# Interleaving the first expert bank's sorted blocks with the last first-layer products of a mixture-of-experts tail

### What does this kernel compute?

```python
def _bank_residual(x2, Wr, br, W1, b1, W2, b2):
    probs = softmax(x2 @ Wr + br)
    expert = argmax(probs, axis=-1)
    gate = take_along_axis(probs, expert[:, None], axis=-1)[:, 0]
    oneh = one_hot(expert, e)
    pos = (cumsum(oneh, axis=0) * oneh).sum(-1) - 1
    keep = pos < CAP
    slot = expert * CAP + minimum(pos, CAP - 1)
    buf = zeros((e * CAP, d)).at[slot].add(where(keep[:, None], x2, 0.0)).reshape(e, CAP, d)
    h = gelu(einsum('ecd,edf->ecf', buf, W1) + b1[:, None, :])
    out = einsum('ecf,efd->ecd', h, W2) + b2[:, None, :]
    y = out.reshape(e * CAP, d)[slot]
    return y * (gate * keep)[:, None]

y = gelu(x2 @ Ws1 + bs1) @ Ws2 + bs2                       # shared
y = y + _bank_residual(x2, Wr_sp, br_sp, W1_sp, b1_sp, W2_sp, b2_sp)
y = y + _bank_residual(x2, Wr_fq, br_fq, W1_fq, b1_fq, W2_fq, b2_fq)
x = x + y
```

### What was edited?

The order of the work is changed, not its amount. Bank 0's scatter is cut into one step for each 125 nodes and put between the weight units on GpSimd, and the weight units are reordered (bank 1's W1 ahead of most of bank 1's W2; the shared weights between them). On TensorE two of bank 0's block products now follow each of the first-layer products 15 to 18, with the transposes ahead of them; the remaining four follow product 19, then the shared MLP's first layer, then bank 1's transposes and blocks, and last the bias products and the shared second-layer products. One rotation of five PSUM banks (`TURN`, `bank_free`) serves all of these products. VectorE and ScalarE follow the same order. SyncE issues `read_back(0)` among the loads of the weight units, and `read_back(1)` after all of bank 0's block stores (before: after eight of them). GpSimd's gather of bank 0 also waits for the shared first layer.

```diff
--- before.py
+++ after.py
@@ -362,9 +362,9 @@
             "W1": [W1.rearrange(nat, p=128)], "W2": [W2.rearrange(nat, p=128)]}
         w1_of, w2_of = (W1_sp, W1_fq), (W2_sp, W2_fq)
 
-        UNITS = ([(1, 0, e) for e in range(E)] + [(2, 0, e) for e in range(E)] + [(1, 2, 0), (2, 2, 0)] +
-                 [(2, 1, e) for e in range(3)] + [(1, 1, e) for e in range(4)] +
-                 [(2, 1, e) for e in range(3, E)] + [(1, 1, e) for e in range(4, E)])
+        UNITS = ([(1, 0, e) for e in range(E)] + [(2, 0, e) for e in range(E)] + [(1, 1, e) for e in range(4)] +
+                 [(1, 2, 0)] + [(2, 1, e) for e in range(3)] + [(2, 2, 0)] + [(1, 1, e) for e in range(4, E)] +
+                 [(2, 1, e) for e in range(3, E)])
         UNIT = {u: n for n, u in enumerate(UNITS)}
 
         def unit_in(n):
@@ -384,13 +384,27 @@
             return raw, w1_hi[e // 4][:, :, e % 4, :], w1_lo[e // 4][:, :, e % 4, :]
 
         H_BANK = [7, 4, 3, 5, 6]
-        END = [0, 1, 2, 6, 7]
-
-        def y_bank(j):
-            return H_BANK[j % 5]
+        TURN = [("h", m) for m in range(3 * NT + 1)]
+        for i in range(4):
+            TURN += [("o", 2 * i), ("o", 2 * i + 1), ("h", 3 * NT + 1 + i)]
+        TURN += ([("o", j) for j in range(8, NB)] + [("s", 0), ("s", 1)] + [("o", j) for j in range(NB, 2 * NB)] +
+                 [("e", t) for t in range(NT)])
+        AT = {a: n for n, a in enumerate(TURN)}
+
+        def turn_bank(what, i):
+            return H_BANK[AT[what, i] % 5]
 
         def y_done(j):
             return (y_act, y_dve)[j % 2], j // 2 + 1
+
+        def bank_free(what, i):
+
+            before, i = TURN[AT[what, i] - 5]
+            if before == "o":
+                return y_done(i)
+            if before == "s":
+                return hidden_ready, 4 * NT + i + 1
+            return h_used, (4 * NT if before == "e" else 0) + i + 1
         ROWS = [(0, 112), (112, TP)]
 
         C_G1, C_BE1, C_G2, C_BE2, C_BK, C_B1, C_EXP = 0, 4, 8, 12, 16, 24, 28
@@ -526,9 +540,6 @@
             sp.dma_start(out_bias[2 * E:2 * E + 1, :], bs2.rearrange("(a n) -> a n", a=1)).then_inc(bias_in, 16)
             for b in range(2):
                 sp.dma_start(slot_dram[b].rearrange("(k s) f -> s k f", s=128), back[:, :, :]).then_inc(zeroed, 16)
-            for n in range(RAWS, len(UNITS)):
-                load_unit(n)
-
             def read_back(b):
 
                 sp.wait_ge(scattered[b], 16 * NT)
@@ -540,11 +551,13 @@
                 done, count = y_done(j)
                 sp.wait_ge(done, count)
                 sp.dma_start(y_dram[j // NB][j % NB * 128:(j % NB + 1) * 128, :], ybuf[:, j % NB, :]).then_inc(y_out[j // NB], 16)
-            read_back(0)
+            for n in range(RAWS, len(UNITS)):
+                if n == UNIT[2, 1, 4]:
+                    read_back(0)
+                load_unit(n)
             for j in range(NB):
-                if j == 8:
-                    read_back(1)
                 store_block(j)
+            read_back(1)
             for j in range(NB, 2 * NB):
                 store_block(j)
             for t in range(NT):
@@ -685,19 +698,20 @@
                     pool.wait_ge(unit_hi, k + 1)
                     pool.tensor_tensor(lo, raw, hi.bitcast(F32), ALU.subtract).then_inc(unit_lo, 1)
 
-            def scatter(b):
+            def scatter(b, t):
 
                 pool.wait_ge(slots_ready, 1)
                 if b == 0:
                     pool.wait_ge(zeroed, 32)
-                for t in range(NT):
-                    pool.wait_ge(hidden_ready, 2 * (b * NT + t + 1))
-                    pool.indirect_dma_start(slot_dram[b], bass.IndirectOffsetOnAxis(ap=slot_u[:, t, b:b + 1], axis=0),
-                                            picked[b][:, t, :], None).then_inc(scattered[b], 16)
+                pool.wait_ge(hidden_ready, 2 * (b * NT + t + 1))
+                pool.indirect_dma_start(slot_dram[b], bass.IndirectOffsetOnAxis(ap=slot_u[:, t, b:b + 1], axis=0),
+                                        picked[b][:, t, :], None).then_inc(scattered[b], 16)
 
             def gather(b):
 
                 pool.wait_ge(y_out[b], 16 * NB)
+                if b == 0:
+                    pool.wait_ge(h_mm, 4 * NT + 2)
                 for t in range(NT):
                     pool.indirect_dma_start(got[b][:, t, :], None, y_dram[b],
                                             bass.IndirectOffsetOnAxis(ap=slot_u[:, t, b:b + 1], axis=0)
@@ -712,16 +726,19 @@
                 pool.tensor_scalar(x1_shift[:, t:t + 1], stat[:, t, 0:1], rstd[:, t:t + 1], -1.0, ALU.mult, ALU.mult
                                    ).then_inc(x1_shift_ready, 1)
 
-            unit_rest(UNIT[2, 0, 0], UNIT[2, 1, 3])
+            unit_rest(UNIT[2, 0, 0], UNIT[1, 1, 0])
             own_step(pool.tensor_copy(out_b_hi[:], out_bias[:]))
             own_step(pool.tensor_tensor(out_b_lo[:], out_bias[:], out_b_hi[:].bitcast(F32), ALU.subtract))
+            unit_rest(UNIT[1, 1, 0], UNIT[1, 2, 0])
+            for t in range(NT):
+                scatter(0, t)
+                unit_rest(UNIT[1, 2, 0] + t, UNIT[1, 2, 0] + t + 1)
+            unit_rest(UNIT[1, 1, 4], len(UNITS))
             pool.wait_ge(route_t_ready, 1)
             own_step(pool.tensor_copy(route_hi[:], route_t[:]))
             pool.tensor_tensor(route_lo[:], route_t[:], route_hi[:].bitcast(F32), ALU.subtract).then_inc(route_split, 1)
-            unit_rest(UNIT[2, 1, 3], UNIT[1, 1, 4])
-            scatter(0)
-            unit_rest(UNIT[1, 1, 4], len(UNITS))
-            scatter(1)
+            for t in range(NT):
+                scatter(1, t)
             gather(0)
             gather(1)
 
@@ -1001,7 +1018,7 @@
                 target = picked[b][:, t, :]
                 for i in range(4):
                     e = b * E + q % 2 * 4 + i
-                    source = ps[0:TP, H_BANK[m % 5], i * FF:(i + 1) * FF]
+                    source = ps[0:TP, turn_bank("h", m), i * FF:(i + 1) * FF]
                     if q % 2 == 0 and i == 0:
                         step = dve.tensor_scalar(target, source, hot[:, t, e:e + 1], None, ALU.mult)
                     else:
@@ -1096,31 +1113,33 @@
                 dve.wait_ge(o_mm, j + 1)
                 if j >= NB:
                     dve.wait_ge(y_out[0], 16 * NB)
-                dve.tensor_copy(ybuf[:, j % NB, :], ps[:, y_bank(j), :]).then_inc(y_dve, 1)
-
-            for m in range(3, 4 * NT):
+                dve.tensor_copy(ybuf[:, j % NB, :], ps[:, turn_bank("o", j), :]).then_inc(y_dve, 1)
+
+            for m in range(3, 3 * NT):
                 pick(m)
-                if m > 3 * NT + 1:
-                    rest_of_block_rows(0, m - 3 * NT - 2)
+            rest_of_block_rows(0, 0)
+            for i in range(5):
+                pick(3 * NT + i)
+                if i < 2:
+                    rest_of_block_rows(0, i + 1)
+                take_block(2 * i + 1)
+            take_block(NB - 1)
             for h in range(2):
                 dve.wait_ge(hidden_ready, 4 * NT + h + 1)
                 hi, lo = (a[:, h * HALF:(h + 1) * HALF] for a in (hg_hi, hg_lo))
                 own_step(dve.tensor_copy(hi, hid[:, h, :]))
                 dve.tensor_tensor(lo, hid[:, h, :], hi.bitcast(F32), ALU.subtract).then_inc(hg_ready, 1)
-            for j in range(1, NB, 2):
-                take_block(j)
             for g in range(3):
                 rest_of_block_rows(1, g)
             for j in range(NB + 1, 2 * NB, 2):
                 take_block(j)
+            for t in range(NT):
+                dve.wait_ge(ffn_mm, t + 1)
+                dve.tensor_tensor(x1[:, t, :], ps[0:TP, turn_bank("e", t), :], x1[:, t, :], ALU.add).then_inc(h_used, 1)
             dve.wait_ge(got_sp, 16 * NT)
+            dve.wait_ge(h_used, 5 * NT)
             for t in range(NT):
                 dve.tensor_tensor(x1[:, t, :], x1[:, t, :], got[0][:, t, :], ALU.add).then_inc(dve_own, 1)
-                n[0] += 1
-            for t in range(NT):
-                dve.wait_ge(ffn_mm, t + 1)
-                dve.wait_ge(dve_own, n[0])
-                dve.tensor_tensor(x1[:, t, :], ps[0:TP, END[t], :], x1[:, t, :], ALU.add).then_inc(dve_own, 1)
                 n[0] += 1
             for t in range(NT):
                 dve.wait_ge(got_fq[t], 16)
@@ -1409,21 +1428,22 @@
                 act.wait_ge(o_mm, j + 1)
                 if j >= NB:
                     act.wait_ge(y_out[0], 16 * NB)
-                act.activation(ybuf[:, j % NB, :], ps[:, y_bank(j), :], ACT.Copy).then_inc(y_act, 1)
-            unit_round(12, 25)
+                act.activation(ybuf[:, j % NB, :], ps[:, turn_bank("o", j), :], ACT.Copy).then_inc(y_act, 1)
+            unit_round(12, UNIT[1, 2, 0])
             for t in range(NT):
                 gated_rows(0, t)
-                unit_round(25 + t, 26 + t)
-            unit_round(30, len(UNITS))
-            for t in range(NT):
+                unit_round(UNIT[1, 2, 0] + t, UNIT[1, 2, 0] + t + 1)
```

(76 more changed lines are left out.)

### What did one profiled run look like?

The page is one execution under the profiler, slowest core; times in us unless marked ns, Lnnn a source line. Parts: engine busy times, 40 slices in busy tenths (PEclk is TensorE's granted clock), DMA queues, the critical chain, the costliest instruction groups (busy, mean ns, idle before and its releaser), DMA issues.

```text
span 548.9 us, 7424 instructions
## 1 busy us (share of the span) xinstructions
PE 476.9 (87%) x2586; PEld 341.0 (62%) x2586; DVE 227.6 (41%) x559; ACT 179.9 (33%) x388; POOL 199.7 (36%) x217
## 2 busy tenths in 40 slices
PE   2788899889999998899999999999999997459760
PEld 2344457676656546665778787777778875347630
DVE  4889942213527184522200233101568453224442
ACT  2799662213200227111500434104474321113300
POOL 2103000361306124935077160502659773110412
PEclk9999999989999999999999999999999998768895
DMA  5999999869999698773070003031425422004765
GB/s 121 412 425 420 424 388 347 327 210 372 405 416 348 211 418 309 267 267 110 1 236 31 1 1 98 3 116 39 116 76 174 117 60 61 10 11 172 227 219 181
DMA packets 39636, 111.88 MB, mean 204 GB/s; under 512 B 6711, under 2 KB 12966, under 8 KB 31150
## 3 DMA queue, kind: packets, MB, share of 16 engines
q1 hardware_dynamic: 36558, 108.16, 54.1%
q0 software_dynamic: 3040, 3.22, 2.4%
HBM read 97.37 MB, written 13.98 MB: 203 GB/s over the span
## 4 chain that ended last, share of the span: by engine, by line
PE 70%; issue 9%; POOL 6%; DMA 6%; DVE 3%; ACT 3%; SPq 1%; DVEq 0%; POOLq 0%
PE ps L1437 15%; PE ps L1439 14%; PE ps L1438 14%; PE ps L1461 9%; PE ps L1796 9%; DMA ring<-in_L_gnn_basis_dram 3%; PE ps L1522 3%; POOL got L702 2%; PE ps L1641 2%; POOL w_lo L686 1%; ACT h_tmp L1198 1%; DMA got<-y_dram,slot_u 1%; POOL slot_dram L695 1%; PE ps L1445 1%; DMA y_dram<-ybuf 1%
## 5 line engine op out<-in xcount | busy, mean ns | idle before, releaser
L1461 PE MATMUL ps<-ring,sel_att 128*32 128x512 f32 x512 | 66.0, 602 | 6.7 <-DMA ring<-in_L_gnn_basis_dram 3.3
L1437 PE MATMUL ps<-piece_hi,ht_hi 128*125 128x512 f32 x140 | 56.1, 401 | 0.8 <-PE ps L1439 0.6
L1438 PE MATMUL ps<-piece_lo,ht_hi 128*125 128x512 f32 x140 | 55.1, 394 | 0.0
L1439 PE MATMUL ps<-piece_hi,ht_lo 128*125 128x512 f32 x140 | 55.1, 394 | 0.0
L629 POOL CAST piece_hi<-piece_raw 128x512 fp32r<-128x512 f32 x28 | 19.8, 708 | 94.2 <-issue 69.9
L953 DVE SCALAR_TENSOR_TENSOR u_lo<-ps,gates,u_hi 125x512 fp32r<-125x512 f32 x20 | 15.0, 751 | 94.1 <-ACT u_hi L1346 94.1
L686 POOL TENSOR_TENSOR w_lo<-unit_raw,w_hi 128x512 fp32r<-128x512 f32 x32 | 40.5, 1288 | 32.8 <-ACT w_hi L1328 32.8
L630 POOL TENSOR_TENSOR piece_lo<-piece_raw,piece_hi 128x512 fp32r<-128x512 f32 x28 | 37.8, 1349 | 13.6 <-issue 11.4
L1796 PE MATMUL ps<-u_hi,cf 125*125 125x512 f32 x100 | 39.9, 399 | 1.3 <-PE ps L1439 1.3
L803 DVE TENSOR_SCALAR oh_n<-iota_n,keys 125x626 f16<-125x626 f16 x100 | 37.6, 376 | 7.6 <-PE ps L1522 5.6
L1796 PE MATMUL ps<-u_lo,cf 125*125 125x512 f32 x100 | 39.4, 394 | 0.0
(11 more groups left out here) (321 smaller groups left out, 988.2 us busy)
## 6 DMA issues: line engine op xcount, KB each, us to landing
ring<-in_L_gnn_basis_dram SPq DMA_DIRECT2D x64, 1024.0 KB, 9.5
y_dram<-ybuf SPq DMA_DIRECT2D x24, 256.0 KB, 2.0
rel_dram<-stag SPq DMA_DIRECT2D x16, 256.0 KB, 8.5
w_raw<-rel_dram SPq DMA_DIRECT2D x8, 512.0 KB, 6.8
unit_raw<-in_L_ffn_W_sp_dram SPq DMA_DIRECT2D x16, 256.0 KB, 2.8
unit_raw<-in_L_ffn_W_fq_dram SPq DMA_DIRECT2D x16, 256.0 KB, 2.9
piece_raw<-in_L_mix_Wkqv_dram SPq DMA_DIRECT2D x3, 1024.0 KB, 10.6
piece_raw<-in_L_mix_W_dram SPq DMA_DIRECT2D x2, 1024.0 KB, 10.4
```

The lines of the kernel that those rows point to most:

```text
L1437: pe.matmul(target, a_hi, b_hi, start=first, stop=False, skip_group_check=skip)
L1438: pe.matmul(target, a_hi, b_lo, start=False, stop=False, skip_group_check=skip)
L1439: return pe.matmul(target, a_lo, b_hi, start=False, stop=last, skip_group_check=skip)
L1461: last = pe.matmul(ps[32 * c:32 * c + 32, rel_bank(ch), :], sel_att[:, ch // CHUNKS, g].rearrange("p r q -> p (r q)"), ring[slot][:, c * D ...
```

### How fast was the old version?

| what | value |
|---|---|
| time, median of 3 runs | 548.9 us (548.0 to 550.09) |
| profiled execution, its own time | 550.79 us |
| its span in the profile | 548.9 us |
| mean granted TensorE clock | 0.959 |
| TensorE (PE) busy | 476.9 us, 87% |
| VectorE (DVE) busy | 227.6 us, 41% |
| ScalarE (ACT) busy | 179.9 us, 33% |
| GpSimd (POOL) busy | 199.7 us, 36% |
| DMA | 111.88 MB, mean 204 GB/s |

### What was expected?

TensorE was taken to bound the stretch from 452.6 to 506.3 us; 14.5 (waits) + 5 (clock) - 1.3 (read-back) + 3 (end) = 21 us gained, so 528 us, range 519 to 537.

### Faster or slower?

The kernel now needs 4.7% less time.

The changed kernel takes 522.51 us (median of 4 runs, 521.89 to 525.78) against 549.41 us (548.0 to 550.09); the ratio is 0.9526, with a 95% interval of 0.9481 to 0.957. The forecast was 528 us in a range of 519 to 537.

A forecast was written before the change was run, and what follows sets the result against it.

The forecast's parts named there:

- 14.5 us of TensorE's waits: Stretch from 452.6 to 506.3 us: of 16.5 us of TensorE waits 2 stay, 14.5 us gained.
- 5 us of clock: Same stretch: with fewer gaps the clock stays up, so 37.2 busy us become about 32, 5 us gained.
- 1.3 us lost at a read-back: Before bank 1's transposes: TensorE's wait for the read-back grows from 4.2 to about 5.5 us, 1.3 lost.
- 3 us at the end: After bank 1's last block, 27.0 us: bank 0's gather runs further ahead of the stores, 2 to 4 us gained.
- The failed step: Bank 0's transposes: independent products behind each hide the VectorE and ScalarE chain, whose waits were 7.9 and 4.0 us.
- The rival: Late loads delay ScalarE, interleaved pairs wait on one PSUM bank: five 4 us waits, about 553 us; slower 0.03.

### Why was the prediction right, and where its reason was wrong?

The kernel went from 549.41 to 522.51 us; 528 was forecast, from four terms: 14.5 us of TensorE's waits, 5 us of clock, 1.3 us lost at a read-back, 3 us at the end. The times below are medians; lengths of stages are those of one profiled execution of each kernel.

**The main cause is the order of work on VectorE and ScalarE.** Before, these two engines split a transposed group of expert bank 0 into high and low parts only behind the pick, gelu and gate of a first-layer product that TensorE issued after that transpose. TensorE's step behind that product (the next group of transposes, or the shared first layer) writes the same PSUM bank 0 and so has to wait for the split; three times it stood still for 4.0 us. The change does the split first. With that order alone put into the kernel before, four lines moved, the time was 532.33 us, 16.9 us less; the whole change gave 26.9. Whether separate PSUM banks for the three groups would have removed the waits as well was not tried.

**The second cause is GpSimd's order.** The split of bank 1's last W1 weights stood behind the whole scatter of bank 0, and TensorE waited 3.4 us for it. With the scatter cut into steps between the weight units, the units reordered and the first read-back issued among the weight loads, and nothing else, that wait was gone and the kernel before took 542.44 us, 6.8 less; these three were not tried apart. Both moves together gave 525.17 us, and their ratios multiply (0.9691 x 0.9891 = 0.9585, measured 0.9571). What the change has beyond them, 522.51 for 525.17 us, is not clear of the spread of the runs.

**The interleaving, to which the prediction gave the waits, gained nothing that can be measured.** The failed step is "puts two independent block products, then a first-layer product, behind each transpose, so that the chain through VectorE and ScalarE runs beside TensorE". With the interleaving alone taken out of the changed kernel the time was 521.63 us, its ratio of 0.9493 (0.9439 to 0.9548) within the interval of the whole change (0.9481 to 0.957). One first-layer product of 2.8 us behind a transpose covers the split (0.6 us on ScalarE, 0.7 on VectorE) once the split comes first. That the forecast came out near was in this respect luck: the order that took the waits away came with the change, and the forecast gave them to something else. Whether the interleaving with the old order of split and pick would have hidden the chain, no run shows. The Trainium skill, Perfetto Trace Analysis, "Optimization Strategy", says that interleaving regimes with different busiest engines may improve performance, and to look for what blocks the gaps and make it start sooner; here the second advice is what paid (16.9 us). It is no test of the first, since TensorE bounds both of the stretches that were interleaved.

**The waits and the clock.** The waits were sized well: 16.1 us gone, 14.5 expected. The term of the clock was mis-sized most, the prediction's "I estimate that the 37.2 busy us become about 32": the products of that stage, 37.2 us busy at a granted clock of 0.78, took 27.4 at 1.00, so 9.8 us in place of 5. In the kernel before, the matmuls behind each 4 us wait ran 0.43 us apart at a granted clock of 0.50 to 0.51 (from 472.3 to 477.0 us, for one), those at the end of a long stretch of work 0.23 us apart at 1.00 (463.0 to 466.6): the 1.2 and the 2.4 GHz level. Of the waits none of this length was left in the stage, and the clock did not fall in it at all. The Trainium skill, TensorE: Matmul & The Clock Gate, "HAM oscillation — how this bites in real kernels", describes this cost, matmuls that run slow behind every wait; the trace agrees for this stage (0.43 us behind the waits of 4 us).

**The read-back** cost 1.4 us more, 1.3 expected. Bank 1's blocks behind it took 0.7 us longer (12.1 for 11.4, at a granted clock of 0.79 for 0.85), which the forecast left out.

**The end**, from bank 1's last block to the last store, gave 4.6 us, 3 expected, for the reason given: bank 0's gather runs ahead of bank 1's stores and no longer beside them. Before, bank 1's gather could start 10.0 us after bank 1's last block (531.9 against 521.9); after, 4.0 (501.6 against 497.6). With bank 0's gather held back by some 11 us, bank 1's gather in the changed kernel started 9.9 us after the last block again, the end took 26.4 us in place of 22.4, and the kernel 526.54 us in place of 522.51. This part rests on a place in SyncE's queue that looked like a loss: bank 1's read-back issued after all of bank 0's stores. Put four stores earlier, in the changed kernel without interleaving, it shortened TensorE's wait from 5.5 to 3.8 us and gained nothing: 525.0 for 521.6 us, with intervals that overlap, because bank 0's stores then landed later, its gather slid onto bank 1's stores, and the last stage grew from 22.3 to 26.7 us. The lengths of the last stage fall into two groups, by whether bank 0's gather runs beside bank 1's stores: 27.0 (before), 25.1 (the split first, alone), 26.4 (the early scatter, alone), 26.0 (both moves), 26.4 (gather held back), 26.7 (early read-back), against 22.4 (the change) and 22.3 (the change without interleaving). The Trainium skill, DMA: Bandwidth & Descriptors, "Issuing engines are not separate DMA queues", states that transfers started by different engines run on the same 16 DMA engines and interleave; these runs agree, since stores that SyncE started landed some 6 us later beside a gather that GpSimd started (9.9 for 4.0 us after the last block).

**The rival** that every interleaved pair waits on a shared PSUM bank did not come true: no such wait is in the trace, and ScalarE was done with the last weight units at 452.9 us and split bank 0's first group next, before TensorE needed that PSUM bank again at 455.3.

### What carries over to other kernels?

When TensorE waits for a chain through helper engines, read which step of the chain it needs, and whether that step is late or only stands behind other work in its engine's program; putting it first took 16.9 us here for four moved lines, and more independent work between the steps added nothing that can be measured. Look also at what the wait protects: here it was one PSUM bank that every group used in turn. Test the parts of such a change alone before crediting the largest edit. A wait that grows is not always a loss: the transfer moved ahead to shorten it may push another one onto the path that sets the end.

### What did the runs show of the hardware that was not expected?

TensorE's clock also fell with no wait just before it. In the changed kernel TensorE stood still from 479.9 to 485.5 us, ran the next products at the low clock, was at full clock (1.00) from about 490.8 us, and fell to the low level again near 500.8 us (0.51 until 507.7), in the middle of the bias products and with no gap since 485.5. Windows of the kernel after, the bias and shared products:

```profile
core 0: us, PE busy (x) PEld busy (x) DVE busy (x) ACT busy (x) POOL busy (x), PEclk, DMA share, GB/s
497.60:501.00 3.40, 3.40 (x15) 2.63 (x15) 0.69 (x1) 0.13 (x1) 0.00 (x0) 0.99 0.83 317
501.00:508.20 7.20, 7.20 (x17) 4.80 (x16) 2.77 (x4) 0.00 (x0) 5.39 (x5) 0.53 0.35 89
```

These products took 10.6 us of TensorE's time. In the kernel that is without the interleaving and has the early read-back, the same products in the same order took 7.5 us at a granted clock of 1.00, so the fall cost about 3.1 us; before, with bias and shared products alternating, they took 8.9 us, also at 1.00. The slow products are on the chain that ended last, followed by VectorE's additions; how much of the 3.1 us the kernel would give back is not shown. Where all bias products came first, as in the change, the fall was seen in the runs with a read-back wait of 5.1 us or more and not in the one with 3.8; where bias and shared products alternate, as before, it was not seen. What causes it was not tried.
